# Two product tiles instead of three, and two PSUM banks that hold the first layer's sums all through

## What was changed

`upsum` has two tiles instead of three. The two banks set free (`h1bank`) hold the four output blocks of the first layer from the first group of z to the last: each group, when it is complete, is multiplied by its part of W_top1 and added there (`take_group`, at the units in `take_at`). ScalarE reads the sums once per half (`relu_layer1`). `part`, `lay_out` and the four `layer1` visits of `abank` are gone. Gathers are issued feature by feature, every 2 or 3 units, from unit 6 on, all of half 0 before half 1; before, each pair was issued 20 units ahead of its use, and the first ten of half 1 were mixed in among half 0's. In half 1, and from n = 12 in half 0, two pairs of features are turned in one visit of `abank` ("xx") and emptied in one activation. The visits of `abank` lie three units apart where that can be. The unit after an S unit isn't S, the last stretch of half 1 is all T, and the last 14 units hold no S instead of the last 12. Matmuls of the units, the multiplications and the 160 gathers are the same in form.

```diff
-U_TILES = 3
+U_TILES = 2
...
-
-GATHER_FIRST, GATHER_AHEAD, GATHER_OTHER, GATHER_STEP = 10, 20, 22, 6
-
-NO_SCALAR = 12
-
-LATE_UNITS = 14
+PAIRED_FROM = 12
+
+
+GATHER_FIRST, GATHER_FROM, GATHER_STEP = 10, 6, 5
+
+APART = 3
+
+NO_SCALAR = 14
...
-                last = n == N // 2 - 1 and m + 8 > many - 4
+                last = n == N // 2 - 1 and (s == 1 or m + 8 > many - 4)
...
-                        may = [by for by, share in zip("SVH", at[1:]) if share > 0 and (by != "S" or len(units) < total - NO_SCALAR)]
+                        may = [by for by, share in zip("SVH", at[1:]) if share > 0 and (by != "S" or len(units) < total - NO_SCALAR and units[-1]["by"] != "S")]
...
-    ROOMS = 2
+    ROOMS = 3
...
-    early = [g for g in range(G[1]) if group_end(1, g) <= NU - LATE_UNITS]
-    late = sorted([g for g in range(G[1]) if g not in early], key=lambda g: group_end(1, g))
-    assert late[-1] == counts[1][0] - 1
...
-    def place(u, what, step=1):
-        while u in taken:
-            u += 1
-        taken.add(u)
-        bank_at.setdefault(min(u, NU), []).append(what)
-        return u + step
-
+    def place(u, what, step=APART, down=False):
+        apart = APART
+        at = u
+        while any(x in taken for x in range(at - apart + 1, at + apart)):
+            at += -1 if down else 1
+            if down and at < u - APART:
+                at, apart = u, apart - 1
+        taken.add(at)
+        bank_at.setdefault(min(at, NU), []).append(what)
+        return at + step
+
+
+    turn_of = {}
     for q in range(1, NQ):
-        n = stretches[q]["n"]
+        s, n = stretches[q]["s"], stretches[q]["n"]
         at = stretches[q]["first"]
-        back = TURNS_BACK[q] if q < len(TURNS_BACK) else TURN_BACK
-        at -= back
-        if n == 0 and stretches[q]["s"] == 1:
-            at = stretches[q + 1]["first"] - TURN_BACK - 2
-        if not back:
-
-            bank_at.setdefault(at, []).append(("x", stretches[q]["s"], n))
-            taken.add(at)
-        else:
-            place(at, ("x", stretches[q]["s"], n))
+        if s == 1 or n >= PAIRED_FROM:
+            if n % 2 == 0:
+                turn_of[(s, n)] = turn_of[(s, n + 1)] = ("xx", s, n)
+                place(min(at, stretches[q + 1]["first"] - 1) - TURN_BACK - (2 if s == 1 and n < 6 else 0), ("xx", s, n), down=True)
+            continue
+        turn_of[(s, n)] = ("x", s, n)
+        at -= TURNS_BACK[n]
+
+        bank_at.setdefault(at, []).append(("x", s, n))
+        taken.add(at)
+    turn_of[(0, 0)] = ("x", 0, 0)
...
-    after = max(after, max(group_end(0, g) for g in range(G[0])) + 2)
-    for m in range(M1):
-        after = place(after, ("layer1", 0, m), 3)
-    reload_after = after
-    for m in range(M2):
-        after = place(after, ("layer2", 0, m), 3)
-    after = place(after, ("layer3", 0, 0))
...
-    for g in sorted([g for g in early if g >= counts[1][0]], key=lambda g: group_end(1, g)):
+    for g in sorted(range(counts[1][0], G[1]), key=lambda g: group_end(1, g)):
         after = place(max(after, group_end(1, g) + 1), ("group", 1, g))
-    after = max([after] + [group_end(1, g) + 2 for g in early])
-    for m in range(M1):
-        after = place(after, ("part", 1, m), 2)
-    assert after < NU
-    for g in sorted([g for g in late if g >= counts[1][0]], key=lambda g: group_end(1, g)):
-        if max(after, group_end(1, g)) < NU - 1:
-            after = place(max(after, group_end(1, g)), ("group", 1, g))
-            assert after < NU
+        assert after - APART < NU
+
+    take_at = {}
+    taken_at = {}
...
+        for g in sorted(range(G[s]), key=complete):
+            if (s, g) != (1, counts[1][0] - 1):
+                taken_at[(s, g)] = min(max(after, complete(g) + 2), NU)
+                take_at.setdefault(taken_at[(s, g)], []).append((s, g))
+                after = taken_at[(s, g)] + 2
+    first_taken = [[g for u in sorted(take_at) for x, g in take_at[u] if x == s][0] for s in range(HALVES)]
+    last_taken = [[g for u in sorted(take_at) for x, g in take_at[u] if x == 0][-1], counts[1][0] - 1]
+    relu_at = taken_at[(0, last_taken[0])] + 1
+    after = relu_at + 4
+    for m in range(M2):
+        after = place(after, ("layer2", 0, m))
+    after = place(after, ("layer3", 0, 0))
...
     gather_at = {}
-    for q in range(NQ):
-        s, n = stretches[q]["s"], stretches[q]["n"]
-        if s == 0 and n >= GATHER_FIRST or s == 1:
-            at = stretches[q]["first"] - GATHER_AHEAD
-            if s == 1 and n < GATHER_FIRST:
-                at = GATHER_OTHER + GATHER_STEP * n
-            assert at <= stretches[q]["first"] - GATHER_AHEAD
-            gather_at.setdefault(max(at, 0), []).append((s, n))
+    at = GATHER_FROM
+    for s, n in [(0, n) for n in range(GATHER_FIRST, NC)] + [(1, n) for n in range(NC)]:
+        for x in range(2):
+            gather_at.setdefault(at + x * GATHER_STEP // 2, []).append((s, 2 * n + x))
...
+        h1bank = ps("h1bank", [P, 2, BANK])
...
+        def h1_home(m):
+            return h1bank[:, m // 2, m % 2 * PB:(m % 2 + 1) * PB]
...
-                if not reloaded and stretches[loads[x - W_SLOTS]]["end"] > reload_after:
-
-                    sp.wait_ge(abank_full, bank_count[("layer1", 0, M1 - 1)])
+                if not reloaded and stretches[loads[x - W_SLOTS]]["end"] > relu_at:
+
+                    sp.wait_ge(l1_done, M1 // 2)
                     sp.dma_start(w1[:, 0:G[1], :], W_top1[1][:, 0:G[1], :]).then_inc(w1_in, 16)
...
-            def turn_x(s, n):
-                pe.wait_ge(gathered[s][n], 16 * 2 * PER)
+            def turn_x(s, n, many):
+                for x in range(many):
+                    pe.wait_ge(gathered[s][n + x], 16 * 2 * PER)
                 take_abank()
-                for c in range(PER):
-                    last = pe.transpose(abank[:, c * P:(c + 1) * P],
+                for x in range(many):
+                    for c in range(PER):
+                        last = pe.transpose(abank[:, x * PB + c * P:x * PB + (c + 1) * P],
+                                            emb[:, s * PER + c, 2 * (n + x):2 * (n + x) + 2, :].rearrange("p i e -> p (i e)"), ident[:])
...
+            def take_group(s, g):
+                if g == first_taken[s]:
+                    pe.wait_ge(weights_in, WEIGHTS)
+                    pe.wait_ge(w1_in, 16 * (s + 1))
+                    if s:
+
+                        pe.wait_ge(h1_ready, M1)
+                if g < counts[s][0]:
+                    pe.wait_ge(zbank_free, zbank_count[(s, g)])
+                else:
+                    pe.wait_ge(abank_free, bank_count[("group", s, g)])
+                for m in range(M1):
+
+                    last = layer1(h1_home(m), s, m, g, g == first_taken[s] and m % 2 == 0, g == last_taken[s] and m % 2 == 1)
+                    if g == last_taken[s] and m % 2 == 1:
+                        last.then_inc(l1_done, 1)
...
+                for s, g in take_at.get(u, []):
+                    take_group(s, g)
...
-            s = HALVES - 1
-            homes = [(abank[:, 0:PB], None)] + [(upsum[x % U_TILES][:, h, 0:PB], x) for x, h in ((NU - 3, 0), (NU - 3, 1), (NU - 2, 0))]
...
-            for g in in_the_end:
-                turn_group(s, g)
-            pe.wait_ge(abank_free, events[0])
             rest = [x for at in sorted(sum_at) if at >= NU for x in sum_at[at]]
             for x in rest[:-2]:
                 sum_unit(x)
-            for m in range(M1 - 1):
-                lay_out(m)
-            for x in rest[-2:-1]:
+            for s, g in take_at.get(NU, []):
+                take_group(s, g)
+            for x in rest[-2:]:
                 sum_unit(x)
-            lay_out(M1 - 1)
-            sum_unit(rest[-1])
-            pe.wait_ge(zbank_free, len(zbank_order))
-            for m in range(M1):
-                layer1(homes[m][0], s, m, late, False, True).then_inc(l1_done, 1)
+            take_group(1, counts[1][0] - 1)
...
+            def relu_layer1(s):
+                for m in range(M1):
+                    act.wait_ge(l1_done, s * M1 // 2 + m // 2 + 1)
+                    act.activation(h1[:, m, :], h1_home(m), ACT.Relu, bias=b1[:, m:m + 1]).then_inc(h1_ready, 1)
+
             empty_abank("x", 0, 0)
             for u in range(NU + S_LAG):
+                if u == relu_at:
+                    relu_layer1(0)
...
```

More of the change, by code:

```diff
@@ L237, in pairwise_tower_kernel @@
         after = place(max(after, group_end(0, g) + 1), ("group", 0, g))
-    after = max(after, max(group_end(0, g) for g in range(G[0])) + 2)
-    for m in range(M1):
-        after = place(after, ("layer1", 0, m), 3)
-    reload_after = after
-    for m in range(M2):
-        after = place(after, ("layer2", 0, m), 3)
-    after = place(after, ("layer3", 0, 0))
-    assert reload_after < min(group_end(1, g) for g in range(G[1]) if g >= ROOMS)
     def room(s, g):
@@ L251, in pairwise_tower_kernel, with complete @@
     after = 0
```

(104 more changed lines are left out.)

## What the kernel has to compute

```python
e = jnp.stack([tbl_f[ids[:, f]] for f in range(40)], axis=1)      # 512 x 40 x 64
p, q = e[:, rowidx], e[:, colidx]                                  # all pairs i < j
z = jnp.einsum('bie,fie,bif->bi', p, param, q)                     # 512 x 780
h = jnp.concatenate([z, dense_ctx], axis=1)                        # 512 x 796
h = jnp.maximum(h @ W_top1 + b_top1, 0.0)                          # 512
h = jnp.maximum(h @ W_top2 + b_top2, 0.0)                          # 256
y = h @ W_top3
```

## The kernel as it stood

| | |
|---|---|
| time, median of 3 runs (lowest to highest) | 403.56 us (402.3 to 404.77) |
| profiled execution: time, span | 403.11 us, 401.3 us |
| TensorE matmul busy | 324.9 us (81%) |
| VectorE busy | 259.6 us (65%) |
| ScalarE busy | 263.9 us (66%) |
| GpSimd busy | 212.7 us (53%) |
| mean granted TensorE clock | 0.936 |

### Its profile

One profiled execution on the slowest core, in us unless ns is written; L12 is line 12 of the kernel. 1 busy time (PEld: TensorE's weight loads), 2 busy tenths in 40 slices (PEclk: granted clock), 3 DMA queues, 4 the chain that ended last, 5 costly groups with the idle time before them and its releaser, 6 DMA issues.

```text
span 401.3 us, 7213 instructions
## 1 busy us (share of the span) xinstructions
PE 324.9 (81%) x2152; PEld 159.9 (40%) x2152; DVE 259.6 (65%) x273; ACT 263.9 (66%) x2057; POOL 212.7 (53%) x214
## 2 busy tenths in 40 slices
PE   0267719969975888979899869879999999599967
PEld 0132305424432343435545435324444434256535
DVE  0113825967794888789763454729999998645820
ACT  1001776767879598976850575989999999845002
POOL 5666677787788788771105513446665553211300
PEclk9998977997999799989999989969999999889989
DMA  3123583533433242300042225423444331000000
GB/s 70 48 60 70 147 296 93 166 119 84 160 94 102 91 138 84 101 19 14 2 123 65 64 66 211 136 84 101 124 162 169 106 102 70 1 0 2 0 2 0
DMA packets 12937, 35.59 MB, mean 89 GB/s; under 512 B 4705, under 2 KB 5985, under 8 KB 11618
## 3 DMA queue, kind: packets, MB, share of 16 engines
q1 hardware_dynamic: 7778, 29.88, 22.6%
q0 software_dynamic: 5120, 5.25, 6.2%
HBM read 35.12 MB, written 0.00 MB: 88 GB/s over the span
## 4 chain that ended last, share of the span: by engine, by line
PE 30%; ACT 29%; POOL 25%; issue 9%; DVE 3%; DMA 3%; DVEq 0%
ACT prod L683 27%; POOL emb L410 22%; PE upsum L562 9%; PE abank L469 6%; PE zbank L514 4%; PE upsum L557 3%; POOL prod L430 3%; DVE prod L647 3%; DMA emb<-tbl,rows_id 2%; PE upsum L526 1%; ACT xT L662 1%; PE abank L494 1%; PE abank L448 1%; PE upsum L530 1%; PE upsum L598 1%
## 5 line engine op out<-in xcount | busy, mean ns | idle before, releaser
L683 ACT ACTIVATE prod<-prod 128x64 f32<-128x64 f32 x992 | 237.2, 252 | 5.8 <-DVE prod L647 5.8
L683 ACT ACTIVATION_READ_ACCUMULATOR prod<-prod 128x1 f32 x992 | 197.2, 199 | 0.0
L410 POOL DMA_INDIRECT emb<-tbl,rows_id x160 | 151.4, 946 | 84.4 <-issue 42.7
L647 DVE TENSOR_TENSOR prod<-upsum,emb 128x1024 f32<-128x1024 f32 x112 | 132.6, 1220 | 51.9 <-PE upsum L562 51.6
L562 PE MATMUL upsum<-w,xT 64*128 64x512 f32 x448 | 124.8, 655 | 9.6 <-DVE prod L647 8.5
L430 POOL TENSOR_TENSOR prod<-prod 128x512 f32<-128x512 f32 x48 | 60.6, 1271 | 79.5 <-DVE prod L647 79.1
L647 DVE TENSOR_TENSOR prod<-upsum,xT 128x1024 f32<-128x1024 f32 x68 | 80.7, 1218 | 26.6 <-PE upsum L557 25.3
L557 PE MATMUL upsum<-xT,w 64*128 64x256 f32 x544 | 77.1, 408 | 7.5 <-DVE prod L647 6.7
L557 PEld LDWEIGHTS upsum<-xT,w 64*128 64x128 f32 x544 | 52.5, 196 | 36.0 <-DVE prod L647 16.2
L562 PEld LDWEIGHTS upsum<-w,xT 64*128 64x128 f32 x448 | 39.3, 194 | 54.2 <-DVE prod L647 26.0
L662 ACT ACTIVATE xT<-abank 128x256 f32<-128x256 f32 x40 | 15.2, 380 | 57.8 <-PE abank L448 57.7
(11 more groups left out here) (46 smaller groups left out, 149.9 us busy)
## 6 DMA issues: line engine op xcount, KB each, us to landing
w<-W_top SPq DMA_DIRECT2D x2, 1792.0 KB, 9.4
emb<-tbl,rows_id POOLq DMA_INDIRECT x160, 2.5
w<-param SPq DMA_DIRECT2D x2, 1248.0 KB, 5.3
w<-param SPq DMA_DIRECT2D x2, 1152.0 KB
w<-param SPq DMA_DIRECT2D x2, 1120.0 KB, 5.0
w<-param SPq DMA_DIRECT2D x2, 1024.0 KB, 4.8
w<-param SPq DMA_DIRECT2D x2, 992.0 KB
w<-param SPq DMA_DIRECT2D x2, 896.0 KB, 4.6
```

The lines of the kernel that those rows point to most:

```text
L410: pool.indirect_dma_start(emb[:, c, f, :], None, tables[f], bass.IndirectOffsetOnAxis(ap=rows_id[:, c, f:f + 1].bitcast(U32), axis=0),).th ...
L647: dve.tensor_tensor(to.rearrange("p (h q) -> p h q", h=2), t[:], f.broadcast_to([P, 2, BANK]), ALU.mult).then_inc(multiplied, 1)
L683: last = act.activation(ring[:, x * E:(x + 1) * E], ring[:, x * E:(x + 1) * E], ACT.Copy, accum_out=z_view(u)[:, x:x + 1])
```

## Timing with the edit

The kernel now needs 7.3% less time.

| | before | after |
|---|---|---|
| time, median of 10 runs (lowest to highest) | 403.4 us (402.3 to 405.5) | 374.05 us (372.84 to 375.69) |
| span of the profiled execution | 401.3 us | 372.1 us |
| TensorE, VectorE busy | 324.9, 259.6 us | 315.2, 265.8 us |
| ScalarE, GpSimd busy | 263.9, 212.7 us | 231.2, 217.3 us |
| mean granted TensorE clock | 0.936 | 0.991 |

The ratio is 0.927, with an interval of 0.925 to 0.930: 7% faster. ScalarE has 54 S units instead of 62, at 3.82 us each; TensorE's and VectorE's work is nearly what it was. So time that was lost in waits is gone.

The account below looks back on a forecast made before the run. GpSimd's order was taken to bound 60 to 170 us, TensorE 200 to 260, three full engines 280 to 340. 403.6 - 15 - 5 - 4 + 5 = 385 us; predicted 386, range 371 to 405 us.

Parts of the forecast that it names:

- the first named cause: From 60 to about 170 us GpSimd's program order bounds the kernel; its row for 120 to 140 us is nearly full.
- Gathers and adds: Half 0's gathers and the halving adds wait less; about half of VectorE's 18.6 and 14.4 us of waits go, 15 us.
- First layer: Middle: matmuls lose waits for ScalarE's sums, 5 us; end: laying out and most late matmuls go, 4 us.
- Two tiles: Where three engines are full, TensorE waits for each multiplication but one; costs 5% of some 100 us, 5 us.
- The strongest way to the other side: Each sum, turn or reduction stalls TensorE or VectorE, 0.25 us in 200 units, 50 us; some 415 us; slower 0.16.

## Looking back

### Why the prediction was right, and where it was off

The forecast was faster, 386 us, with 371 to 405 us as the range; 374.05 us was measured, 29.4 us less than before. The direction and the first named cause, GpSimd's order of work, were right. The sum, 385 us, was 11 us off, and it came that near partly by luck, as its misses have both signs: the gathers were counted too low, the lost tile too, and the rule for S units and the paired turns weren't counted.

**The main cause is the spread of the gathers.** With the new gathers alone put into the kernel before (feature by feature, evenly over the units) it took 380.2 us, 23.3 of the 29.4 us. GpSimd does its gathers and its halving adds (the adds that VectorE's sums of the H units wait for) in program order, and one gather follows the other at 1.25 us. Before, the program asked it, between units 22 and 76, for 17 pairs of features, ten of them for half 1, whose first pair is turned at unit 92; 68 gathers and 14 adds of 1.27 us are about 103 us (an estimate from these durations), while these units took about 70 us once nothing held them up. VectorE waited for the adds, TensorE for VectorE. The kernel before, at 85 us (start us, us, what; in brackets the engine's wait ahead of it):

```profile
85.35 0.94 POOL L410 DMA_INDIRECT emb<-tbl,rows_id  x1 [0.30 <-issue]
86.31 2.47 POOL L430 TENSOR_TENSOR prod<-prod 128x512 f32<-128x512 f32 x2
87.61 0.69 DVE L621 TENSOR_REDUCE z<-prod 128x16 f32<-128x512 f32 x1 [3.75 <-POOL prod L430]
```

The dose shows it: waits for the adds of 18.6 us go with 403.4 us, 8.9 us with 390.7 (half 1's first ten pairs moved by 24 units), 1.2 us with 382.0 (even spread, four gathers at once), none with 380.2 (even spread, two at once).

**Gathers and adds: counted at 15 us, 23.3 alone.** The step counted about half of VectorE's waits from 60 to 180 us, 18.6 us for adds and 14.4 us for products. With the new gathers alone all of the first went and 12.3 us of the second stayed, 8.9 of them one wait at the start of the stretch. So 20.7 us of waits went, and the halving was the miss. What the step also left out is the clock: behind a long stop TensorE came back at half of it. Stretches of 5 us of the kernel before:

```profile
core 0: us, PE busy (x) PEld busy (x) DVE busy (x) ACT busy (x) POOL busy (x), PEclk, DMA share, GB/s
...
85.00:90.00 5.00, 1.20 (x6) 0.51 (x4) 2.39 (x4) 1.92 (x15) 4.42 (x5) 0.85 0.32 120
90.00:95.00 5.00, 5.00 (x22) 1.68 (x18) 3.61 (x6) 2.36 (x19) 3.77 (x4) 0.50 0.15 26
95.00:100.00 5.00, 5.00 (x36) 2.58 (x35) 3.97 (x4) 5.00 (x42) 4.11 (x4) 0.97 0.45 117
```

TensorE is busy 1.20 of 5 us, and in the next 5 us its granted clock is 0.50, 1.2 of 2.4 GHz. Its timeline in the kernel before shows the price:

```profile
84.56 1.13 PE L562 MATMUL upsum<-w,xT 64*128 64x512 f32 x4
89.48 2.08 PE L562 MATMUL upsum<-w,xT 64*128 64x512 f32 x4 [3.80 <-DVE prod L647]
```

The same four matmuls take 1.13 us ahead of the wait and 2.08 us behind it. The Trainium skill, "TensorE: Matmul & The Clock Gate", section "What's actually happening", says that the throttled state is the default and that activity releases it; the trace agrees behind this wait (0.50, then 0.97, with TensorE busy all the time), but not at the start of the span, where the clock is 1.00 from 0 to 5 us, ahead of the first matmul. Between 80 and 180 us three stretches of 20 us had a clock of 0.83, 0.83 and 0.91 in the kernel before and of 1.00 with the new gathers alone; how much of the 23.3 us this is, no run separates. In after the clock is below full only from 55 to 65 us, where TensorE stood still for 7.77 us until a gather landed.

**First layer: 5 us in the middle and 4 at the end, 9.4 measured.** Putting `part` and the visits of `abank` back into after, with nearly all else kept, cost 9.4 us. The sum of this term was right, its split wasn't: that kernel is 1.5 us behind after at unit 130, when half 0's first layer is through in both, 1.1 at unit 172, 5.1 at unit 190 and 8.9 at the end of the span. So nearly all of it is won in the last 28 units, where `part` and the laying out were. The middle wasn't free of waits: in before, ScalarE waited 19.0 us for the four visits of half 0, and TensorE then for ScalarE's sums. But the prediction also let the matmuls move at no cost, and some move where TensorE had no room for them. From unit 130 to 172, where it was busy 53.3 of 54.1 us before, the kernel with two tiles alone took 60.1 us, and with two tiles and the first layer's banks, which put 5.9 us of matmuls there, 68.4 us. How much of the difference is these matmuls stays open, as the kernel without the banks, but with the rule for S units and the paired turns, took 66.9 us there too.

**Two tiles: counted at 5 us, too little.** With two tiles alone the kernel before took 411.5 us, 7.9 more; from unit 130 to 172, where three engines had been full, it lost 6.0 us, near the 5 us that were counted for such stretches. In a kernel that GpSimd doesn't hold up the price is known only within bounds: the new gathers alone gave 380.2 us, and with two tiles, the rule for S units and the paired turns added, though without the first layer's banks, 383.5 us. That makes the tile 3.2 us if the rule and the turns are worth nothing there, and some 13.6 us if they are worth the 10.4 us that they are in after (both estimates). The strongest way to the other side, a wait at every unit, is seen in its form but not in its size. TensorE's waits for VectorE at the units in after (us in total, times, longest):

```profile
PE upsum L586 <- DVE prod L655: 9.0, 17, 0.7
PE upsum L581 <- DVE prod L655: 7.0, 15, 0.6
```

No wait is longer than 0.7 us, and from 65 us on the clock stays full.

**The rule for S units and the paired turns: not counted, 10.4 us.** With both undone, and the spacing of the visits of `abank` with them, after took 384.4 us. They shorten ScalarE's queue (231.2 us busy for 262.7 with both undone), in which the copies that empty `abank` stand. Which of them does more wasn't tried.

**The parts don't add up**, so the share of each depends on what it is added to. Four runs show it, all with the old rule for S units and single turns (the lower row has the last stretch of half 1 all T as well):

| | old gathers | even gathers |
|---|---|---|
| three tiles, first layer through `abank` | 403.59 us | 380.24 us |
| two tiles, first layer in its own banks | 392.87 us | 384.40 us |

The gathers are worth 23.3 us in the upper row and 8.5 us in the lower; trading the tile for the banks brings 10.7 us with the old gathers and costs 4.2 us with the even ones. The prediction gave this trade 9 us less 5, a gain of 4 us. Behind the gathers, everything else together is worth 6.2 us: the trade costs, and the rule and the turns bring that back and a little more. A kernel with the even gathers, the rule and the turns, but with three tiles and the first layer through `abank`, wasn't tried; so it isn't shown that the trade pays in after.

### What to carry to other kernels

An engine that issues transfers and also computes should be asked, per unit of the work, for no more than it can do in that unit: add up its gathers and its sums stretch by stretch, and move early requests that nothing needs yet. A long wait can cost more than its own length: here the matmuls behind one of 3.80 us took 2.08 us instead of 1.13, while behind the many waits of up to 0.7 us the clock stayed full. What a buffer given up costs shows where the other engines are full, and it can change sign with the rest: the same trade of a tile for two banks gained 10.7 us in the old kernel and cost 4.2 us once the gathers were even. So its price is measured together with the other parts, not in the old kernel alone.

### What the hardware showed that was not expected

A gather of 128 rows of 256 bytes kept GpSimd 0.95 us, with 0.30 us from one to the next, and landed 2.5 us after its issue, in every kernel here. The Trainium skill, "DMA: Bandwidth & Descriptors", section "Anatomy of one DMA — SWDGE (gpsimd) path", gives about 2.0 us fixed and the bytes at 436 GB/s, which is some 2.1 us for these 32 KB (an estimate from the page); the trace shows 2.5 us. In the kernel before it is the 1.25 us from gather to gather that held up half 0, not the landing: of the chain of work that ended last, the gathers on GpSimd make 22% of the span and their landing 2%; in after they make 8% and 5%.
